# A two-layer graph kernel: message parts cut by VectorE, a later gate product, and a redistributed stretch between the layers

## The edit

The message's three parts are no longer made by rounding on ScalarE. The message and its two remainders are kept as f32, and the matmul reads the upper 16 bits of each, as bf16 with a step of two; VectorE subtracts these upper halves one after the other in step k = 1. `hot_src` moves into the buffer of `hot`. The gate product, its index copy and the puts that follow go from point k = 2 to k = 3. Between the layers GpSimd fills the zero buffers; ScalarE squares for the variances, casts the first high parts and scales x0s; maximum and product become one instruction; a copy falls away; and the large operations come in two halves.

```diff
+        HALVES = [slice(0, 25), slice(25, TILES)]
+        def normalized(dve, to, value, square, rstd, scale_shift=None):
+            V = nc.vector
+            link = lambda ins: dve_link(dve, ins)
+            first = 2 * variances[0] - 2
+            for x in HALVES:
+                link(V.tensor_reduce(row[:, x, 0], value[:, x, :], AX.X, ALU.add))
+                link(V.tensor_scalar(row[:, x, :], row[:, x, :], 1.0 / H, None, ALU.mult))
+                V.tensor_tensor(to[:, x, :], value[:, x, :], row[:, x, :].to_broadcast([P, x.stop - x.start, H]), ALU.subtract).then_inc(s_cent, 1)
+            for k, x in enumerate(HALVES):
+                dve.wait_ge(s_sqr, first + k + 1)
+                link(V.tensor_reduce(row[:, x, 0], square[:, x, :], AX.X, ALU.add))
+            variances[0] += 1
+            V.tensor_scalar(row2[:], row[:], 1.0 / H, None, ALU.mult).then_inc(s_var, 1)
+            dve.wait_ge(s_sqrt, variances[0])
+            link(V.reciprocal(row2[:], rstd[:]))
+            if scale_shift:
...
+            else:
+                link(V.scalar_tensor_tensor(to[:], to[:], 0.0, row2[:].to_broadcast([P, TILES, H]), ALU.max, ALU.mult))
...
-            msg = spare[:, ends[0]:ends[1]].rearrange("p (c h) -> p c h", c=8)
-            msg3 = spare[:, ends[1]:ends[2]].bitcast(BF).rearrange("p (n c k h) -> p n c k h", n=2, c=8, k=3)
-            hot_src = spare[:, ends[2]:ends[3]].bitcast(BF).rearrange("p (n c e k) -> p n c e k", n=3, c=4, k=2)
+            left = spare[:, ends[0]:ends[1]].rearrange("p (n c k h) -> p n c k h", n=2, c=8, k=3)
+            upper = spare[:, ends[0]:ends[1]].bitcast(BF).rearrange("p (n c k h x) -> p n c k h x", n=2, c=8, k=3, x=2)[:, :, :, :, :, 1]
+            hot_src = hot[:].rearrange("p a e k -> p (a e k)").bitcast(BF)[:, 0:3 * 4 * P * 2].rearrange("p (n c e k) -> p n c e k", n=3, c=4, k=2)
...
# GpSimd, point:
-                    if k == 2 and inside(i, 0):
+                    if k == 3 and inside(i, 0):
...
# ScalarE, tile_point:
-                        if 0 <= i < TILES:
-                            act.wait_ge(g_msg, i + 1)
-                            if i >= 2:
-                                act.wait_ge(g_agg, i - 1)
-                            nc.scalar.activation(msg3[:, i % 2, :, 0, :], msg, ACT.Copy).then_inc(g_hi, 1)
-                    if k == 2 and 0 <= i < TILES:
-                        act.wait_ge(g_r, i + 1)
-                        nc.scalar.activation(msg3[:, i % 2, :, 1, :], msg, ACT.Copy).then_inc(g_mid, 1)
...
# VectorE, point: these lines go from k == 2 to the start of k == 3
                             dve.wait_ge(f_gate, i + 1)
...
                             V.tensor_copy(sidx[:, b].rearrange("p (s m) -> p s m", s=2), pos_f[:, b]).then_inc(f_pos, 1)
                             V.tensor_tensor(outrow[:, b, :, 0:H], ps_gate, early[:, b, :, 0:H], ALU.mult).then_inc(f_m1, 1)
...
# VectorE, tile_point:
-                        if 1 <= i:
-                            dve.wait_ge(g_mid, i)
-                            V.tensor_tensor(msg3[:, (i - 1) % 2, :, 2, :], msg, msg3[:, (i - 1) % 2, :, 1, :], ALU.subtract).then_inc(g_lo, 1)
...
                         V.tensor_tensor(msg, msg, rows[:, r, :, 0:H], ALU.add).then_inc(g_msg, 1)
-                    if k == 2 and 0 <= i < TILES:
-                        dve.wait_ge(g_hi, i + 1)
-                        V.tensor_tensor(msg, msg, msg3[:, i % 2, :, 0, :], ALU.subtract).then_inc(g_r, 1)
+                        dve.wait_ge(g_msg, i + 1)
+                        V.tensor_tensor(rest, msg, upper[:, i % 2, :, 0, :], ALU.subtract).then_inc(g_r, 1)
+                        dve.wait_ge(g_r, i + 1)
+                        V.tensor_tensor(last, rest, upper[:, i % 2, :, 1, :], ALU.subtract).then_inc(g_lo, 1)
...
# between the layers; GpSimd, in both blocks:
+                pool.memset(zero[:], 0.0).then_inc(s_zero, 1)
# ScalarE:
+                for k, value in enumerate((acc, hs_n)):
+                    for h, x in enumerate(HALVES):
+                        act.wait_ge(s_cent, 2 * k + h + 1)
+                        nc.scalar.activation(tmp[:, x, :], value[:, x, :], ACT.Square).then_inc(s_sqr, 1)
...
+                    for h, x in enumerate(HALVES):
+                        act.wait_ge(d_half, h + 1)
+                        nc.scalar.activation(u_hl[:, 0, x, 0:H], acc[:, x, :], ACT.Copy).then_inc(d_hi, 1)
+                    nc.scalar.activation(x0s[:], acc[:], ACT.Copy, scale=ALPHA).then_inc(d_x0, 1)
# VectorE:
-                V.memset(zero[:], 0.0).then_inc(s_zero, 1)
...
-                layernorm(dve, acc[:], tmp, rstd, (gam, bet))
+                normalized(dve, acc, tmp, tmp, rstd, (gam, bet))
                 link(V.tensor_tensor(xs[:], xs[:], acc[:], ALU.add))
-                link(V.tensor_copy(tmp[:], xs[:]))
-                layernorm(dve, hs_n[:], tmp, rstd)
+                normalized(dve, hs_n, xs, tmp, rstd)
...
-                V.memset(zero[:], 0.0).then_inc(s_zero, 1)
...
-                    link(V.tensor_scalar(x0s[:], acc[:], ALPHA, None, ALU.mult))
-                    link(V.tensor_copy(u_hl[:, 0, :, 0:H], acc[:]))
-                    V.tensor_tensor(u_hl[:, 0, :, H:2 * H], acc[:], u_hl[:, 0, :, 0:H], ALU.subtract).then_inc(d_u, 1)
+                    dve.wait_ge(d_half, 2)
+                    for h, x in enumerate(HALVES):
+                        dve.wait_ge(d_hi, h + 1)
+                        last = V.tensor_tensor(u_hl[:, 0, x, H:2 * H], acc[:, x, :], u_hl[:, 0, x, 0:H], ALU.subtract)
+                    last.then_inc(d_u, 1)
+                    dve.wait_ge(d_x0, 1)
```

More of the change, by code:

```diff
@@ L119, in gnn_kernel @@
         s_var = sem("s_var")
+        s_cent = sem("s_cent")
+        s_sqr = sem("s_sqr")
+        d_half, d_hi, d_x0 = (sem("d_" + n) for n in ("half", "hi", "x0"))
         s_sqrt = sem("s_sqrt")
@@ L173, in gnn_kernel @@
         g_in = [sem(f"g_in{k}") for k in range(3)]
-        g_low, g_hot, g_tr, g_trc, g_ei, g_prod, g_log, g_lh, g_msg, g_hi, g_r, g_mid, g_lo, g_agg, g_out = (
-            sem("g_" + n) for n in ("low", "hot", "tr", "trc", "ei", "prod", "log", "lh", "msg", "hi", "r", "mid", "lo", "agg", "out"))
+        g_low, g_hot, g_tr, g_trc, g_ei, g_prod, g_log, g_lh, g_msg, g_r, g_lo, g_agg, g_out = (
+            sem("g_" + n) for n in ("low", "hot", "tr", "trc", "ei", "prod", "log", "lh", "msg", "r", "lo", "agg", "out"))
         count = [0]
@@ L210, in layernorm @@
                 link(V.tensor_scalar(to, to, 0.0, None, ALU.max))
+        HALVES = [slice(0, 25), slice(25, TILES)]
[15 more added lines that the diff above has]
+            if scale_shift:
+                g_, b_ = scale_shift
+                link(V.tensor_tensor(to[:], to[:], row2[:].to_broadcast([P, TILES, H]), ALU.mult))
+                link(V.tensor_tensor(to[:], to[:], g_[:].unsqueeze(1).to_broadcast([P, TILES, H]), ALU.mult))
+                link(V.tensor_tensor(to[:], to[:], b_[:].unsqueeze(1).to_broadcast([P, TILES, H]), ALU.add))
+            else:
+                link(V.scalar_tensor_tensor(to[:], to[:], 0.0, row2[:].to_broadcast([P, TILES, H]), ALU.max, ALU.mult))
         def dve_link(dve, ins):
@@ L681, in gnn_kernel @@
             spare = win[:].rearrange("p t e -> p (t e)").bitcast(F32)
-            cells = [3 * 8 * ROW, 8 * H, 8 * 3 * H, 12 * P]
+            cells = [3 * 8 * ROW, 2 * 8 * 3 * H]
             ends = [sum(cells[:k + 1]) for k in range(len(cells))]
             rows = spare[:, 0:ends[0]].rearrange("p (k c e) -> p k c e", k=3, c=8)
-            msg = spare[:, ends[0]:ends[1]].rearrange("p (c h) -> p c h", c=8)
-            msg3 = spare[:, ends[1]:ends[2]].bitcast(BF).rearrange("p (n c k h) -> p n c k h", n=2, c=8, k=3)
-            hot_src = spare[:, ends[2]:ends[3]].bitcast(BF).rearrange("p (n c e k) -> p n c e k", n=3, c=4, k=2)
+            left = spare[:, ends[0]:ends[1]].rearrange("p (n c k h) -> p n c k h", n=2, c=8, k=3)
+            upper = spare[:, ends[0]:ends[1]].bitcast(BF).rearrange("p (n c k h x) -> p n c k h x", n=2, c=8, k=3, x=2)[:, :, :, :, :, 1]
+            hot_src = hot[:].rearrange("p a e k -> p (a e k)").bitcast(BF)[:, 0:3 * 4 * P * 2].rearrange("p (n c e k) -> p n c e k", n=3, c=4, k=2)
             low_b = sb("low_b", [P, 8], BF)
@@ L1015, in tile_point @@
                             for n in range(24):
-                                last = nc.tensor.matmul(ps_agg, hot_src[:, (i - 1) % 3, n // 3 // 2, :, n // 3 % 2], msg3[:, (i - 1) % 2, n // 3, n % 3, :],
+                                last = nc.tensor.matmul(ps_agg, hot_src[:, (i - 1) % 3, n // 3 // 2, :, n // 3 % 2], upper[:, (i - 1) % 2, n // 3, n % 3, :],
                                                         start=(n == 0), stop=(n == 23))
@@ L1094, in point @@
                             V.tensor_scalar(hot_dst[:], ps_across, pidx_f[:], None, ALU.is_equal).then_inc(f_hott, 1)
[L1095 to L1105, removed]
+                    if k == 3 and inside(i, 0):
```

(36 more changed lines are left out.)

## The computation

```python
# N = 6250 nodes, E = 206250 edges, H = 48; src, dst sorted by dst
h = relu(layernorm(x))
# layer 0
gate  = silu(edge_attr @ W1.T + b1) @ W2.T + b2 + sum(emb[z[src]] * (emb[z[dst]] @ adaptW.T))
msg   = gate * h[dst] * (cw * mult[dst])
agg   = segment_sum(msg, src) / clip(segment_sum(mult[dst], src), 1e-8)
x     = x + (layernorm(h + agg) * gamma + beta)
# layer 1: 5 steps over the same edges
h     = relu(layernorm(x)); h0 = h
h     = 0.2 * segment_sum(w * h[row], col) + 0.8 * h0      # five times
x     = x + h
```

## Baseline

| | before |
|---|---|
| median of 3 runs | 2724.23 us |
| profiled execution: time, span | 2718.84 us, 2717.1 us |
| busy: PE, DVE, ACT, POOL | 2079.2, 1554.3, 749.0, 1118.2 us |
| main loop 450 to 1850 us: PE, DVE, POOL busy; granted clock | 1203.85, 919.98, 876.31 us; 0.57 |
| tile stage 1850 to 2050 us: PE, DVE, ACT busy; granted clock | 115.37, 135.67, 84.12 us; 0.55 |
| 2100 to 2150 us: PE, DVE, ACT busy | 5.69, 41.09, 0.58 us |
| 2200 to 2717 us: PE busy, DMA share, granted clock | 483.55 us, 0.91, 0.97 |

### Its profile

One profiled execution on the slowest core, in us unless ns is written; L12 is line 12 of the kernel. 1 busy time (PEld: TensorE's weight loads), 2 busy tenths in 40 slices (PEclk: granted clock), 3 DMA queues, 4 the chain that ended last, 5 costly groups with the idle time before them and its releaser, 6 DMA issues. The chain is left out here.

```text
span 2717.1 us, 80432 instructions
## 1 busy us (share of the span) xinstructions
PE 2079.2 (77%) x31661; PEld 1732.0 (64%) x31661; DVE 1554.3 (57%) x3056; ACT 749.0 (28%) x1753; POOL 1118.2 (41%) x921
## 2 busy tenths in 40 slices
PE   2202898989898989989898997666652499999997
PEld 2200666667666666666666766555542499999997
DVE  4628866666666666666666774766767622222222
ACT  0204333333333333333333333444442000000000
POOL 3760477676767676767676774000000000000000
PEclk9999865565656565656555655555555699999998
DMA  8951121121212121212111122222221599999996
GB/s 253 346 139 24 36 61 57 52 60 50 63 44 67 42 71 37 74 33 76 37 59 53 56 63 89 74 97 97 67 95 41 202 365 342 348 366 347 375 345 229
DMA packets 149121, 361.97 MB, mean 133 GB/s; under 512 B 68521, under 2 KB 76553, under 8 KB 148601
## 3 DMA queue, kind: packets, MB, share of 16 engines
q1 hardware_dynamic: 119072, 312.84, 32.8%
q0 software_dynamic: 29776, 45.27, 6.2%
HBM read 255.83 MB, written 102.19 MB: 132 GB/s over the span
## 5 line engine op out<-in xcount | busy, mean ns | idle before, releaser
L796 POOL DMA_INDIRECT by_tile<-outrow,sidx x404 | 515.4, 1276 | 267.0 <-issue 125.1
L1461 PE MATMUL ps_u<-u_hl,ring 128*128 128x96 f16 (+1 forms) x12005 | 538.9, 208 | 84.0 <-DVE u_hl L1514 69.8
L1461 PEld LDWEIGHTS ps_u<-u_hl,ring 128*128 128x128 fp8e4 x12005 | 538.0, 98 | 84.7 <-issue 84.7
L845 ACT ACTIVATE full<-counts 128x392 fp8e4<-128x392 f32 x800 | 354.2, 494 | 762.0 <-PE counts L913 753.8
L800 POOL DMA_INDIRECT ag<-in_attr,kept x404 | 475.8, 1178 | 214.0 <-issue 102.6
L913 PEld LDWEIGHTS counts<-hot_tile,hot_low 64*128 64x128 f16 x6400 | 277.5, 113 | 323.6 <-issue 179.0
L913 PE MATMUL counts<-hot_tile,hot_low 64*128 64x49 f16 x6400 | 322.4, 210 | 209.5 <-DVE hot_mult L1065 170.7
L919 PE MATMUL ps_tot<-hot_mult,hot_low 128*128 128x98 f16 x3200 | 282.7, 269 | 8.7 <-issue 8.7
L919 PEld LDWEIGHTS ps_tot<-hot_mult,hot_low 128*128 128x128 f16 x3200 | 240.3, 133 | 22.0 <-issue 9.8
L1062 DVE TENSOR_TENSOR hot_low<-cols,e_low 128x2048 f16<-128x2048 f16 x200 | 243.7, 1218 | 0.0
L1073 DVE TENSOR_TENSOR hot<-cols,place 128x4096 f16<-128x4096 f16 x101 | 230.6, 2283 | 0.0
(11 more groups left out here) (267 smaller groups left out, 2414.4 us busy)
## 6 DMA issues: line engine op xcount, KB each, us to landing
ring<-counts_d SPq DMA_DIRECT2D x245, 784.0 KB, 5.9
counts_d<-full SPq DMA_DIRECT2D x50, 784.0 KB
by_tile<-zrows SPq DMA_DIRECT2D x14, 1848.0 KB, 19.9
win<-by_tile SPq DMA_DIRECT2D x98, 264.0 KB, 2.9
ag<-in_attr,kept POOLq DMA_INDIRECT x404
by_tile<-outrow,sidx POOLq DMA_INDIRECT x404
dwin<-by_dst SPq DMA_DIRECT2D x101, 60.0 KB
by_dst<-drow SPq DMA_DIRECT2D x1, 2940.0 KB, 21.0
```

Of the source, the lines that this page charges most:

```text
L796: pool.indirect_dma_start(by_tile[c // 2][:, :], bass.IndirectOffsetOnAxis(ap=sidx[:, b, c:c + 1], axis=0), outrow[:, b, c, :], None).then ...
L845: last = nc.scalar.activation(full[:, slot, h, :, w0:w0 + 8], counts[:, i, 0:8 * TILES].rearrange("p (w t) -> p t w", w=8), ACT.Copy, scal ...
L1461: last = nc.tensor.matmul(ps_u[k][:, j - j0, 0:wide], ring[:, j, t * P:(t + 1) * P], u_hl[:, it % 2, t, 0:wide], start=(t == 0), stop=(t = ...
```

## Timing with the edit

Change in run time: -3.9%.

The changed kernel takes 2616.62 us (median of 4 runs, 2611.02 to 2620.30) against 2723.14 us (4 runs, 2719.55 to 2724.52): the ratio is 0.9609, 95% interval 0.9585 to 0.9633. 2630 us was forecast.

What follows compares the result with a forecast made beforehand. VectorE's queue was taken to set the pace in the tile stage and be the only chain between the layers; TensorE waits on it in the main loop. 2724 - 60 - 20 - 14 = 2630 us, range 2590 to 2668.

Steps and rivals of the forecast that it cites:

- The tile stage: 49 source tiles beside the last count turns: 101 us of stops go, 41 us is lost again, 60 us gained.
- a wait for the logits: Tile stage: VectorE would wait for TensorE's product for the next tile, some 1.3 us in each of 33 turns, 41 us.
- the term for the stops: Tile stage: VectorE's two stops for ScalarE's roundings, 2.1 us a tile, 101 us over 49 tiles, both go.
- The main loop: TensorE waits 107.3 us for hot_mult; with an earlier comparison in two of five pairs, a fifth, 20 us, is gained.
- The way to slower: GpSimd's puts and gathers start a turn later in two of five pairs, 40 pairs by 2.9 us; slower: chance 0.02.
- the worst case: GpSimd's later puts and gathers: all 117 us on the path, the kernel at 2767 us.
- Between the layers: VectorE is the only chain; 17 us of its work leaves, about 3 comes back, 14 us gained.
- The two fills: Between the layers: two memsets of 2.73 us each leave VectorE.

## Review

### Why the prediction was right, and where its sizes were off

The main cause of the measured gain of 106.5 us is that VectorE no longer stands still at two places of its ordered queue while others need it. Three pieces act in three stages: in the two profiled executions 60.1 us were gained in the tile stage, 39.9 us in the main loop and 12.5 us between the layers, and the rest of the kernel, which the change does not touch, took 4.7 us more.

- **The tile stage, forecast 60 us, measured 60.1.** The prediction said that VectorE's two stops a tile for ScalarE's roundings set the pace, 101 us in all. They measured 98.6 us over the stage. With the new message parts alone the stage fell from 385.5 to 324.1 us and the kernel to 2660.42 us, ratio 0.9794 to the kernel before, timed beside it at 2716.08 us. With ScalarE's two conversions of each tile still made, but awaited only two tiles later, it was 323.6 us and the kernel 2658.37 us. So the stops were the cost, and ScalarE's load was none.
- **What comes back there, forecast as a wait for the logits of 41 us: this step missed in its place.** VectorE waits 0.2 us for the logits. The prediction reckoned that TensorE, after a turn's count matmuls, delivers the product for the next tile 1.3 us too late in each of 33 turns. In the trace VectorE meets TensorE's lateness one stop earlier: it waits 23.7 us until TensorE has summed a tile and so freed a slot of the three one-hot buffers, and after its preparation of the next tile the product is there; in other turns the next turn's comparison lies between. The forecast's own figures do not give its 41 us either: 6.0 less 4.3 us is 1.7 us, which makes 56 us over 33 turns and would have left 45 us of gain. What took back 38.5 of the 98.6 us was this new wait of 23.7 us, 3.5 us more for the rows' DMA (19.1 for 15.6), and 11 us in VectorE's own work and short gaps, which the prediction did not have. So the term for the stops was right, and what takes it back came out at nearly its size by other terms; that closeness is luck.
- **The main loop, forecast 20 us, measured 39.9.** The mechanism was right: with the gate product alone moved, TensorE's wait for the next turn's one-hots fell from 70.4 to 10.9 us in the 1150 us between 450 and 1600 us, the loop from 1347.1 to 1305.3 us, the kernel to 2683.30 us beside 2716.08 us. The size was not. The prediction took a fifth of a wait of 107.3 us; but that number was read from 450 to 1850 us, and in the kernel before the loop's last gate product starts at 1667.7 us and the tile stage at 1688.6, so rows of that stretch are not the main loop's alone. Of the 70.4 us between 450 and 1600 us more than four fifths went, not one fifth. 20.6 us came back as a longer wait for gathered rows (1.1 became 21.7 us), which leaves 38 us in that stretch by these two rows, where the whole loop gained 40.
- **The way to slower, puts and gathers a turn later in two of five pairs, forecast as not binding: half right.** The loop did not get longer, but TensorE now waits about 20 us more for gathered rows, and VectorE 74.1 us for puts to land where it had waited 20.8; the forecast of the worst case was 117 us. How near GpSimd's queue is to binding shows when it is disturbed: with two gathers of each pair moved ahead of the puts the main loop took 65.6 us more than in the changed kernel, and with the second two puts moved behind all four gathers 19.4 us more. In both GpSimd itself waited for a put to land, 88.1 and 98.0 us. Neither took the wait for gathered rows away, so its price alone is not shown.
- **Between the layers, forecast 14 us, measured 12.5.** The sum of what left VectorE held in the main, and the stretch is as before when only another piece of the change is made (71.2 us with the message parts alone, 70.3 with the gate product alone). The two fills, forecast at 5.5 us, gave 2 to 4 us, since beside GpSimd's fill one small operation of VectorE took 1.40 instead of 0.12 us and one 2.17 instead of 0.28. With the fills back on VectorE both were short again, and the stretch took 61.9 us in a single run, some 2 us of them a later start. What each of the other moves is worth was not measured alone.

### What to carry to other kernels

In a queue that runs in order, count a stop by what stands behind it: a stop that other engines feel through the next comparison is worth moving behind that comparison, even if the stop itself stays long (of VectorE's wait for TensorE at the gate product 133 of 239 us remained here between 450 and 1600 us). To tell whether a helper engine costs by its work or by being waited for, leave its work in and take the wait out, as here, where the tile stage took 323.6 us with ScalarE's conversions and 324.1 without. And a series of transfers that must land in turn wants other work between them: two other orders of the same eight instructions made the main loop 19 and 66 us longer.

### What the runs showed of the hardware

- Two VectorE operations with one input, on 49 columns, that met GpSimd's fill of 128x3200 ended with the fill. The fills ended at 1986.82 and 2028.64 us, the two operations at 1986.87 and 2028.69, both 0.05 us later. Small fills of VectorE itself beside it kept their usual 0.27 and 0.48 us. The Trainium skill, "SBUF — State Buffer", section "Who interferes with whom", says that a VectorE instruction in a two-port mode and a GpSimd instruction exclude each other for the whole instruction, and that `tensor_scalar` can be such a one; the trace agrees.
- The other way round, GpSimd's indirect DMA instructions, whose indices lie in SBUF, wait for VectorE's comparison of 4096 columns, which has two inputs in SBUF. Of GpSimd's 360 rows between 450 and 1050 us in the changed kernel, 232 are shorter than 1.1 us; all 40 that are longer than 1.9 us end 0.82 to 0.89 us after such a comparison. The same page and section of the Trainium skill says that a VectorE instruction with two SBUF inputs contends with a GpSimd instruction that reads SBUF; these rows agree. One of the 40 in the timeline:

```profile
1002.72 2.29 DVE L1094 TENSOR_TENSOR hot<-cols,place 128x4096 f16<-128x4096 f16 x1
1003.04 2.83 POOL L825 DMA_INDIRECT by_tile<-outrow,sidx  x1 [0.30 <-issue]
```

- Reading every second bf16 of an f32 buffer cost TensorE nothing that shows: between 1720 and 1960 us the tile sums' matmuls with 48 columns lasted 211 ns in the mean before and 209 ns after; the logits' matmuls, whose reading didn't change, went from 187 to 184 ns.
- TensorE's granted clock in the tile stage (1700 to 1950 us) rose from 0.53 to 0.65 as TensorE's busy time there rose from 152.54 to 165.90 us; 1.0 is its level of 2.4 GHz and 0.5 that of 1.2 GHz. With the gate product alone it was 0.55, with the message parts alone 0.65. The logits' matmuls went from 187 to 184 ns only, so little of the stage's gain can be the clock's.
